# Attention stage on eight cores: values product with heads on the partitions, 1/sum from logarithm and exponential, and a new split of work over the engines

**Profiler page.** The page is one execution under the profiler, slowest core; times in us unless marked ns, Lnnn a source line. Parts: engine busy times, 40 slices in busy tenths (PEclk is TensorE's granted clock), DMA queues, the critical chain, the costliest instruction groups (busy, mean ns, idle before and its releaser), DMA issues. The chain is left out here.

```text
span 997.5 us, 15960 instructions; the slowest of 8 cores (982.7 to 997.5 us)
## 1 busy us (share of the span) xinstructions
PE 773.8 (78%) x5800; PEld 562.1 (56%) x5800; DVE 826.8 (83%) x1463; ACT 557.2 (56%) x830; POOL 437.7 (44%) x283
## 2 busy tenths in 40 slices
PE   3969898999999999891566666645847696799995
PEld 1658687888888888781232232324416383455663
DVE  5758897899999999956999999992758765878885
ACT  4455563666656666431687888873834462334341
POOL 1347475788888888855899400001005102000000
PEclk8757786899999999976798999986988597999998
DMA  8700000010000000005222100000004100011101
GB/s 232 209 4 7 4 6 7 27 28 7 7 9 7 7 7 7 1 1 155 81 78 76 43 1 1 1 0 22 1 8 123 48 1 1 16 49 49 48 17 43
DMA packets 36790, 35.84 MB, mean 36 GB/s; under 512 B 12258, under 2 KB 33124, under 8 KB 36708
## 3 DMA queue, kind: packets, MB, share of 16 engines
q1 hardware_dynamic: 36516, 34.25, 11.6%
q0 software_dynamic: 192, 0.52, 0.2%
HBM read 24.28 MB, written 10.49 MB: 35 GB/s over the span
## 5 line engine op out<-in xcount | busy, mean ns | idle before, releaser
L323 POOL TENSOR_TENSOR first_probs<-first_probs,wide 128x1024 f32<-128x1024 f32 x64 | 150.8, 2356 | 120.2 <-DVE wide L644 120.2
L1019 PE MATMUL psum<-w_gu,ffn_in_h 128*128 128x512 f16 x384 | 98.4, 396 | 62.0 <-ACT ffn_in_h L1103 44.9
L395 PE MATMUL psum<-first_vbd,first_probs_t 128*128 128x34 f32 x1024 | 133.4, 289 | 4.4 <-DVE wide L660 4.4
L395 PEld LDWEIGHTS psum<-first_vbd,first_probs_t 128*128 128x128 f32 x1024 | 133.1, 210 | 4.9 <-issue 4.9
L327 POOL TENSOR_TENSOR first_probs<-first_probs,first_row_max 128x1024 f32<-128x1024 f32 x64 | 120.4, 1901 | 5.5 <-DVE first_row_max L651 5.5
L1113 ACT ACTIVATE ffn_x<-psum 128x1536 f16<-128x1536 f32 x64 | 94.5, 1477 | 25.0 <-DVE ffn_in_fold L1243 21.4
L527 ACT ACTIVATE first_probs<-first_probs 128x1024 f32<-128x1024 f32 x64 | 67.4, 1058 | 63.3 <-POOL first_probs L327 62.8
L1019 PEld LDWEIGHTS psum<-w_gu,ffn_in_h 128*128 128x128 f16 x384 | 33.9, 101 | 118.3 <-ACT ffn_in_h L1103 52.4
L1728 PE MATMUL psum<-res 128*128 128x512 f16 x408 | 97.0, 389 | 1.5 <-DVE wide L2049 1.5
L640 DVE TENSOR_TENSOR first_probs<-psum,first_mask 128x1024 f32<-128x1024 f32 x64 | 77.8, 1216 | 10.9 <-PE psum L369 10.7
L523 ACT COPY first_probs_t<-psum 128x512 f32<-128x512 f32 x128 | 68.4, 584 | 23.2 <-PE psum L383 23.1
(11 more groups left out here) (308 smaller groups left out, 1599.3 us busy)
## 6 DMA issues: line engine op xcount, KB each, us to landing
res<-x SPq DMA_DIRECT2D x16, 512.0 KB, 8.7
h_spill<-res SPq DMA_DIRECT2D x32, 256.0 KB, 2.2
res<-expert_cols SPq DMA_DIRECT2D x17, 384.0 KB, 3.3
first_mask<-mask SPq DMA_DIRECT2D x32, 64.0 KB, 3.1
wide<-ctx_T SPq DMA_DIRECT2D x2, 512.0 KB, 3.9
x_spill<-res SPq DMA_DIRECT2D x2, 512.0 KB, 3.9
wide<-x_spill SPq DMA_DIRECT2D x2, 512.0 KB, 6.7
out<-wide SPq DMA_DIRECT2D x8, 128.0 KB, 1.9
```

The lines of the kernel that those rows point to most:

```text
L323: nc.gpsimd.tensor_tensor(v, v, fill[:, t], ALU.add).then_inc(s["filled"], 1)
L395: last = nc.tensor.matmul(ps_v[:, 2 * pair:2 * pair + 2, :].rearrange("p h c -> p (h c)"), probs_t[:, t, a], vbd[:, tile // TPB, pair], st ...
L1019: last = nc.tensor.matmul(g.psum[:, 3 * j + b, :], h16[:, n % 2, k, j, :], w_gu[:, 0, k, S * b:S * (b + 1)], start=(k == 0), stop=(k == KC ...
```

**Timings so far.**

- time, median of 3: 994.78 us (994.66 to 997.38)
- profiled execution: 999.23 us, span 997.5 us
- spans of the cores: 982.7 to 997.5 us
- busy over the span: VectorE 83%, TensorE 78%, ScalarE 56%, GpSimd 44%
- attention stage: ends near 456 us; its 64 row maxima run from 42.9 to 435.9 us
- one step at full clock: 11.20 us (the first fill addition of a step starts at 238.79 and at 249.99 us)
- eight f32 transposes of one tile at full clock: 1.04 us
- ScalarE, one operation: copy of 128x512 from PSUM 0.58, exponential of 128x1024 1.06, norm of 128x256 0.59 us
- GpSimd, one operation: fill addition 2.36, subtraction of the maximum 1.90, bias addition 1.28 us
- VectorE, one operation: maximum 1.21, mask product 1.22, residual 0.68 us

**Task.**

```python
q, k, v = split_heads(layernorm(x) @ Wq + bq), split_heads(ctx @ Wk + bk), split_heads(ctx @ Wv + bv)
score = einsum('bhqd,bhkd->bhqk', q, k) / sqrt(16) * mask
score = where(score == 0, -1e9, score)
align = softmax(score, axis=-1)
x = x + (merge_heads(einsum('bhqk,bhkd->bhqd', align, v)) @ Wo + bo)
```

**Change tried.** The values product is turned round: the block of values, without the ones column, is the loaded operand (32 columns), and the turned probabilities of both tiles stream past it (256 columns). Its output has head channels on the partitions, four products side by side in groups of 32 output partitions. A second set of products with a block of ones gives the sums in the same layout, in another bank. The back-turn of the heads is gone. ScalarE computes 1/sum as exp(-ln(sum)) and VectorE multiplies once per pair of tiles; this now happens a step later, and the projection is at n-8. GpSimd computes the low f16 part of the heads, which VectorE did. The scores are masked and scaled by 1e-9 of the softmax scale, and VectorE forms (v == 0) - v in one operation, so GpSimd adds no fill; the maximum becomes a minimum, and the exponential has scale 1e9. Three bias loads move to ScalarE's queue, the first row statistics come ahead of the bias scaling, and tables of ScalarE are loaded by name at the head of stages, here and in the later ones.

```diff
-    HT, QP, SC, PT, OT, OUT = 1, 2, 4, 5, 6, 7
+    HT, QP, SC, PT, OT, OUT = 1, 2, 4, 5, 6, 8
     SCALE = 0.25 / (WS * WS)
+    SHARP = -ABSENT
...
-        ps_v = ps[:, 5, 0:PAIRS * 2 * VC].rearrange("p (h c) -> p h c", c=VC)
-        ps_o = ps[:, 6, :].rearrange("p (k n) -> p k n", k=KC)
+        ps_o = ps[:, 5, :].rearrange("p (k n) -> p k n", k=KC)
+        ps_d = ps[:, 6, :].rearrange("p (k n) -> p k n", k=KC)
...
-                for n in range(SC, N + SC):
-                    u = n - SC
+                for n in range(SC, N + OT):
                     for t in range(PAIR):
-                        v = probs[:, u % 2, t]
-                        pool.wait_ge(s["fill"], PAIR * u + t + 1)
-                        nc.gpsimd.tensor_tensor(v, v, fill[:, t], ALU.add).then_inc(s["filled"], 1)
-                    for t in range(PAIR):
-                        v = probs[:, u % 2, t]
-                        pool.wait_ge(s["max"], PAIR * u + t + 1)
-                        nc.gpsimd.tensor_tensor(v, v, bc(row_max[:, u % 2, t], 2, KEYS), ALU.subtract).then_inc(s["shifted"], 1)
-                    pool.wait_ge(s["normed"], u + 1)
-                    rows = g.res[:, PAIR * u:PAIR * (u + 1), :]
-                    nc.gpsimd.tensor_tensor(rows, rows, bc(bias[:, :], 1, PAIR), ALU.add).then_inc(s["biased"], 1)
+                        if live(n, SC):
+                            u = n - SC
+                            v = probs[:, u % 2, t]
+                            pool.wait_ge(s["max"], PAIR * u + t + 1)
+                            nc.gpsimd.tensor_tensor(v, bc(row_max[:, u % 2, t], 2, KEYS), v, ALU.subtract).then_inc(s["shifted"], 1)
+                    if live(n, OT):
+                        u = n - OT
+                        pool.wait_ge(s["o_hi"], u + 1)
+                        nc.gpsimd.tensor_tensor(o_parts[:, u % 2, 1], heads_out[:, u % 2], o_parts[:, u % 2, 0], ALU.subtract).then_inc(s["o_lo"], 1)
+                    if live(n, SC):
+                        u = n - SC
+                        pool.wait_ge(s["normed"], u + 1)
+                        rows = g.res[:, PAIR * u:PAIR * (u + 1), :]
+                        nc.gpsimd.tensor_tensor(rows, rows, bc(bias[:, :], 1, PAIR), ALU.add).then_inc(s["biased"], 1)
...
-                def weigh(u, t):
-                    tile = PAIR * u + t
-                    pe.wait_ge(s["p_t_out"], 2 * tile + 2)
-                    if tile:
-                        pe.wait_ge(s["heads"], tile)
+                def weigh(u):
+                    pe.wait_ge(s["p_t_out"], 2 * PAIR * (u + 1))
+                    if u:
+                        pe.wait_ge(s["heads"], u)
                     else:
                         pe.wait_ge(s["v_stored"], B // VB)
-                    for a in range(PAIRS):
-                        pair = PAIR_AT[a]
-                        last = nc.tensor.matmul(ps_v[:, 2 * pair:2 * pair + 2, :].rearrange("p h c -> p (h c)"),
-                                                probs_t[:, t, a], vbd[:, tile // TPB, pair], start=True, stop=True)
+                    for m in range(KC):
+                        for bank in (ps_d, ps_o):
+                            for j in range(PAIRS // KC):
+                                pair, rows = PAIRS // KC * m + j, slice(2 * HD * j, 2 * HD * (j + 1))
+                                left = ones_pair[:, :] if bank is ps_d else vbd[:, PAIR * u // TPB, pair]
+                                last = nc.tensor.matmul(bank[rows, m, :], left, probs_t[:, :, PAIR_AT.index(pair), :], start=True, stop=True)
                     last.then_inc(s["av"], 1)
...
-                    if live(n, OT):
-                        u = n - OT
-                        pe.wait_ge(s["heads"], PAIR * (u + 1))
-                        if u:
-                            pe.wait_ge(s["o_lo"], u)
-                        for t in range(PAIR):
-                            for k in range(KC):
-                                last = nc.tensor.transpose(ps_o[:, k, P * t:P * (t + 1)], heads_out[:, u % 2, t, P * k:P * (k + 1)], g.ident32[:, :])
-                        last.then_inc(s["o_t"], 1)
...
-                        weigh(n - PT, 0)
...
-                        weigh(n - PT, 1)
+                        weigh(n - PT)
...
                 def exponent(u, t):
                     act.wait_ge(s["shifted"], PAIR * u + t + 1)
-                    nc.scalar.activation(probs[:, u % 2, t], probs[:, u % 2, t], ACT.Exp, scale=SCALE).then_inc(s["exp"], 1)
+                    nc.scalar.activation(probs[:, u % 2, t], probs[:, u % 2, t], ACT.Exp, scale=SHARP).then_inc(s["exp"], 1)
...
+                nc.scalar.preload_act_table_set("natural_log_exp_and_others")
...
                 for n in range(N + OUT):
+                    if live(n, OT):
+                        u = n - OT
+                        act.wait_ge(s["av"], u + 1)
+                        if u:
+                            act.wait_ge(s["heads"], u)
+                        nc.scalar.activation(inverse[:, :, :], ps_d[:, :, :], ACT.Ln).then_inc(s["log"], 1)
+                        act.wait_ge(s["log"], u + 1)
+                        nc.scalar.activation(inverse[:, :, :], inverse[:, :, :], ACT.Exp, scale=-1.0).then_inc(s["recip"], 1)
                     if live(n, PT):
                         copy_out(n - PT, 0)
+                    if live(n, PT):
+                        copy_out(n - PT, 1)
                     if live(n, OT):
                         u = n - OT
-                        act.wait_ge(s["o_t"], u + 1)
+                        act.wait_ge(s["heads"], u + 1)
                         if u >= 2:
                             act.wait_ge(s["projected"], u - 1)
-                        nc.scalar.copy(o_parts[:, u % 2, 0], ps_o[:, :, :]).then_inc(s["o_hi"], 1)
-                    if live(n, PT):
-                        copy_out(n - PT, 1)
+                        nc.scalar.copy(o_parts[:, u % 2, 0], heads_out[:, u % 2]).then_inc(s["o_hi"], 1)
...
-                    nc.vector.tensor_tensor(v, ps_s[:, :, :], bc(mask[:, u % MASKS, t], 1, HEADS), ALU.mult).then_inc(s["masked"], 1)
+                    nc.vector.scalar_tensor_tensor(v, ps_s[:, :, :], -SCALE / ABSENT, bc(mask[:, u % MASKS, t], 1, HEADS), ALU.mult,
+                                                   ALU.mult).then_inc(s["masked"], 1)
                     dve.wait_ge(s["masked"], tile + 1)
-                    if u:
-                        dve.wait_ge(s["filled"], tile - 1)
-                    nc.vector.tensor_scalar(fill[:, t], v, 0.0, ABSENT / SCALE, ALU.is_equal, ALU.mult).then_inc(s["fill"], 1)
+                    nc.vector.scalar_tensor_tensor(v, v, 0.0, v, ALU.is_equal, ALU.subtract).then_inc(s["fill"], 1)
 
                 def largest(u, t):
                     tile = PAIR * u + t
-                    dve.wait_ge(s["filled"], tile + 1)
+                    dve.wait_ge(s["fill"], tile + 1)
                     if u >= 2:
                         dve.wait_ge(s["shifted"], tile - 2 * PAIR + 1)
-                    nc.vector.tensor_reduce(row_max[:, u % 2, t], probs[:, u % 2, t], AX.X, ALU.max).then_inc(s["max"], 1)
-
-                def normalise(u, t):
-                    tile = PAIR * u + t
-                    dve.wait_ge(s["av"], tile + 1)
-                    nc.vector.reciprocal(row_sum[:, t], ps_v[:, :, HD]).then_inc(s["recip"], 1)
-                    dve.wait_ge(s["recip"], tile + 1)
+                    nc.vector.tensor_reduce(row_max[:, u % 2, t], probs[:, u % 2, t], AX.X, ALU.min).then_inc(s["max"], 1)
+
+                def normalise(u):
+                    dve.wait_ge(s["recip"], u + 1)
                     if u >= 2:
-                        dve.wait_ge(s["o_t"], u - 1)
-                    nc.vector.tensor_tensor(heads_out[:, u % 2, t].rearrange("p (h d) -> p h d", d=HD), ps_v[:, :, 0:HD],
-                                            bc(row_sum[:, t], 2, HD), ALU.mult).then_inc(s["heads"], 1)
+                        dve.wait_ge(s["o_lo"], u - 1)
+                    nc.vector.tensor_tensor(heads_out[:, u % 2], ps_o[:, :, :], inverse[:, :, :], ALU.mult).then_inc(s["heads"], 1)
...
+                    if live(n, OT):
+                        normalise(n - OT)
                     if live(n, SC):
                         largest(n - SC, 0)
-                    if live(n, PT):
-                        normalise(n - PT, 0)
-                    if live(n, OT):
-                        u = n - OT
-                        dve.wait_ge(s["o_hi"], u + 1)
-                        nc.vector.tensor_tensor(o_parts[:, u % 2, 1], ps_o[:, :, :], o_parts[:, u % 2, 0], ALU.subtract).then_inc(s["o_lo"], 1)
                     if live(n, SC):
                         largest(n - SC, 1)
                     if live(n, QP):
@@ -719,8 +715,6 @@
                         u = n - HT
                         dve.wait_ge(s["h_hi"], u + 1)
```

(40 more changed lines are left out.)

**After the run.** Run time went down by 2.3%.

| | before | after |
|---|---|---|
| time, median | 996.08 us (994.78 in the first three runs) | 972.91 us (971.67 to 973.4, 4 runs) |
| ratio, 95% interval | | 0.977 (0.9748 to 0.9792) |
| profiled execution, span | 999.23 us, 997.5 us | 973.4 us, 971.6 us |
| spans of the cores | 982.7 to 997.5 us | 961.1 to 971.6 us |

The account below looks back on a forecast made before the run. VectorE or TensorE could set the step, with most freed full-clock time lost in a loop through ScalarE of 11.0 to 11.5 us. 994.8 - 10 - 3 + 3, with slightly shorter steps, gave about 986 us, range 955 to 1010.

Parts of the forecast that it names:

- Direction: Whole kernel: forecast to become faster, chance 0.52, against 0.14 within 0.3% and 0.34 slower.
- VectorE floor: Attention step at full clock: fill +0.65, low part 0.68 gone, normalising 1.34 to about 0.68; net 0.7 us less, near 10.5.
- loop through ScalarE: Attention chain from score through exponential, logarithm and weigh to next score but one: 22 to 23 us for two steps.
- the fill was taken at 1.2 us: VectorE's fill test with two f32 operands: expected at 1.2 us instead of 0.88, so +0.65 a step.
- The product: TensorE's values product: 16 f32 products of about 0.43 us, about two at a time, 3.6 us a step.
- Ten long steps win about 1 us each: Attention steps at the lower granted clock, where TensorE is stretched: ten win about 1 us each, -10 in the sum.
- TensorE's 0.7 us less a step: Attention step on TensorE: new product 3.6 us against 3.74 for values and 0.6 for turning the heads.
- The drain: End of the attention stage: one more step of drain costs 3 us.
- the sum: Whole kernel: 994.8 - 10 - 3 + 3, with slightly shorter steps at full clock, given as about 986 us.
- its -3: A term of 3 us less in the sum for the whole kernel; the prediction names no place for it.
- The rival that was named: TensorE's 32 f32 instructions do not overlap: 6.8 us instead of 3.7, step almost 14, about 1060 us; no chance of its own.

**Why the prediction was wrong in its size.**

**What the change is worth, and why.** The kernel went from about 996 to 972.9 us. A step handles two tiles; steps are counted from the first mask product. VectorE, the engine with the masks, row maxima and splits, set the full-clock step before and after (48.9 of 50 us busy in both). TensorE did not: the turned product alone took it from 47.3 to 37.4 of 50 us, and the step went from 11.2 to 11.4. In order, the one-operation fill alone costs 10 us (1006.0 us, the step 11.5), the turned product with it takes 17.6 off (988.4, step 11.3), and the low part of the heads moved to GpSimd another 15.4 (972.9, step 10.8). So the main cause is work taken off VectorE: the normalisations go from 1.34 to 0.68 us a step, and the low part, 0.83 us there, leaves. Both count only with the new fill, which takes two additions of 2.36 us a step off GpSimd: with the old fill the kernel took 995.7 us with the turned product, and 996.4 with the turned product and the moved low part. In the last of these GpSimd was busy 47.1 of 50 us, VectorE's fill test took 1.58 us on average instead of 0.69, and the step was 11.9; whether GpSimd's load or this stretching sets that step, no run separates. The turned product is not what makes the low part count: with the new fill, the old product and the low part left out but for 8 of its 256 columns the kernel took 992.9 us, 13.1 less than with the new fill alone. It does put the heads into SBUF, where GpSimd reads them; before they lay in PSUM, and no kernel here lets GpSimd read PSUM.

**Direction: right. Full-clock step: under the forecast, by another mechanism.** A VectorE floor near 10.5 us and a loop through ScalarE of 11.0 to 11.5 were forecast. The step was 10.8, set by VectorE. The floor lay 0.3 above the forecast, mainly since the fill was taken at 1.2 us and took 1.42 (slowest core, 100 to 360 us): it takes 1.23 alone, and 1.73 to 2.04 beside GpSimd's low part or bias addition.

**The loop through ScalarE: not in the steady steps, but seen in five others.** In the ninth to the thirteenth step ScalarE also makes two copies of keys of 0.7 us each. Those five steps took 57.0 us before and 59.5 after on core 1, where five of 10.8 would be 54. One of them after, from the copies on:

```profile
194.35 1.32 ACT L496 ACTIVATE wide<-first_k_parts,head_col 128x512 f16<-128x512 f16 x2
...
197.43 1.06 PE L385 MATMUL psum<-ident,first_probs 128*128 128x128 f32 x8 [3.19 <-ACT first_probs_t L516]
...
201.55 0.88 DVE L711 SCALAR_TENSOR_TENSOR first_q_parts<-psum,query_bias,first_q_parts 128x256 f16<-128x256 f32 x2 [1.12 <-ACT first_q_parts L527]
```

The key copies, then logarithm and exponential, stand ahead of the probability copies in ScalarE's queue. TensorE waited 3.19 us for these, against 2.0 at most in the later steps, and VectorE stood behind it. This is read from the trace: no run took the key copies away, and the clock drops in three of the five steps too.

With the low part back on VectorE the same five steps took 64.4 us, so 4.9 of the 15.4 us lie there, and not in the steady step. There GpSimd held the low part up:

```profile
197.56 1.90 POOL L322 TENSOR_TENSOR first_probs<-first_row_max,first_probs 128x1024 f32<-128x1024 f32 x1 [6.00 <-DVE first_row_max L651]
197.73 2.28 DVE L704 TENSOR_TENSOR wide<-wide 128x512 f16<-128x512 f32 x1 [0.24 <-ACT wide L556]
```

**The product: wrong by a factor of two.** It was put at 3.6 us a step from 0.43 us for one f32 product and two at a time (16 x 0.43 / 2 is 3.4), and takes 1.93. With the same products ordered so that four in a row share an output group, it took 4.50 us, or 0.28 for each of sixteen: the transposes were a poor price for it, and the overlap is 2.3-fold over the whole product. That costs little of the answer by itself, as TensorE did not set the step. By the forecast's own sum, 1.7 us less in a loop of 22 to 23 is 10.2 to 10.6 a step, under VectorE's 10.8, which fits the steady steps.

**The first eight steps: the step of the prediction that failed.** "Ten long steps win about 1 us each" seems to be TensorE's 0.7 us less a step, stretched by a low clock (0.77 from 100 to 150 us). The first eight alone won 16.6 us, and most of that is idle time of VectorE that went away. Core 1 from the first to the ninth mask product, before and after:

```profile
37.37:164.50 127.13, 95.65 (x855) 82.43 (x856) 103.83 (x209) 65.85 (x115) 76.53 (x40) 0.83 0.08 24
```

```profile
34.50:145.00 110.50, 73.68 (x813) 53.75 (x814) 99.55 (x178) 72.25 (x126) 43.56 (x28) 0.86 0.12 34
```

VectorE was idle 23.3 us there before and 11.0 after, 12.3 less, and had 4.3 us less work. Its waits from 36 to 150 us say for what. Before, slowest core, and the same view after:

```profile
DVE first_row_sum L656 <- PE psum L395: 8.3, 6, 5.4
DVE first_probs L640 <- PE psum L369: 5.4, 6, 1.9
```

```profile
DVE first_q_parts L711 <- ACT first_q_parts L527: 5.8, 3, 4.0
DVE first_probs L645 <- PE psum L371: 4.4, 4, 3.2
```

Before, VectorE stood 8.3 us in its queue at the reciprocal, 5.4 of them behind a product that took 3.47 us for one tile at half clock, with the second row maximum waiting behind the reciprocal. After, the normalisation comes a step later and this wait is gone. How much of the gain is this place in the order and how much the shorter product is not proved. The same product made long, 4.50 us, gave 113.2 instead of 110.5 us, but at a higher granted clock (0.92 against 0.86), so 2.7 us is the least that length is worth. A run that put a wait back had to move the product forward too, and the move alone took the eight steps from 110.5 to 135.0 us by another route. By parts: the turned product is worth 8.0 us there with the old fill (127.1 to 119.1), 9.2 with the new one (124.0 to 114.8), and 13.4 against the kernel with new fill, old product and hardly any low part (123.9); the fill 3.1 to 4.9; the low part's move 4.3 in the end (114.8 to 110.5), but leaving it out with the old product gave 0.1.

**The drain and the sum: wrong.** One more step was priced at +3 us; from the first mask product of the last step to the last residual it took 26.2 instead of 28.3 us. The sum 994.8 - 10 - 3 + 3 is 984.8, which shorter steps would lower and not raise to 986, and its -3 has no source; the nearest to it are 2.8 us at the first mask product of core 1, within the spread of the cores, and 1.3 us of the last 23 steps. Against -10 and +3 stand -16.6 and -2.1, and these two terms make up nearly all of the miss.

**Not foreseen: the clock.** The last 23 steps gained 1.3 us where 0.4 each would be 9. Against 10.8 us a step, 5.0 of the 7.8 us missing lie in the ninth to the sixteenth step, where the key copies and drops of the clock fall together, and 2.8 in the last fifteen, where every fourth step takes 11.7 and its follower 11.1. In each step of 13 or 11.7 us the granted clock was at 1.2 instead of 2.4 GHz for 3.4 us; on core 1 a query product that takes 1.47 us took 2.57. With the low part on VectorE the clock was 1.00 from 250 to 400 us at 37 to 38 of 50 us busy on TensorE, and with the product made long from 150 to 400 us at 46.7; with the new fill alone, at 46.9, it was 0.97 from 250 to 300 us. So the busy share alone does not sort the runs, and why the drops come stays open.

The rival that was named, products that do not overlap and a time of 1060 us, did not happen; even with four in a row on one output group they gave 995.8.

**What to carry to other kernels.**

Where three engines are nearly full, price a bundle of changes as a new load table for all of them, and only then add or drop parts: here the new fill alone made the kernel 10 us slower and the turned product alone changed nothing, and yet with that fill the product was worth 17.6 us and a move of 0.83 us a step off the fullest engine another 15.4. An operation moved in an in-order queue can weigh more than its length: the same 1.93 us of products issued ahead of the query product cost 76.5 us. And look at the stage's first steps apart from the steady ones; three quarters of this gain lay in a quarter of the steps.

**What the runs showed of the hardware.**

VectorE and GpSimd held each other up for whole operations. The fill with two SBUF operands takes 1.23 us alone; issued 0.52 us into GpSimd's low part of 1.17 us it took 1.73 and ended 1.08 us after the low part did, and the GpSimd addition issued during it took 2.27 instead of 1.28 us and ended 1.14 us after it. The old one-operand test did the same (0.69 alone, 2.24 behind a GpSimd addition, ended 0.56 after it). The mask product, which reads PSUM, and the row maximum or minimum, which has one SBUF operand, took 1.20 to 1.23 us in all kernels. The Trainium skill, "SBUF — State Buffer", section "SBUF: two separate sides", calls the pair of SBUF ports that the two engines share an exclusive lock, taken for the whole instruction by the operation that starts first, for VectorE operations with two SBUF inputs or in a two-port mode, against GpSimd operations that read SBUF. The trace agrees: in each of these pairs the operation that was issued first kept its own time. An operation which leaves VectorE for GpSimd therefore comes back in part as a wait: with the low part on GpSimd the two fills of a step took 0.18 us longer than with it on VectorE (1.49 against 1.40 each on core 1, 200 to 390 us), against the 0.83 us that it took there.

Products of 32 output columns ran in parallel on four groups of output partitions: 8 instructions of 256 f32 columns took 0.43 to 0.46 us together, or 0.054 an instruction, against 0.141 in line, 2.6 times. The Trainium skill, "TensorE: Matmul & The Clock Gate", section "Why this matters for your kernels", gives 2.38 for three such groups at 512 columns; no run here has three.
